# Rows of weight blocks reordered in memory, so that the k-th rows of the sixteen DMA engines follow each other

## What was changed

On the host, the 128 rows of `w_first` and of each block of `w_pairs` are reordered: of the rows for partitions 8e to 8e + 7, the j-th goes to place 16j + e in memory. The source of the transfer is described by `by_engines` as 16 x 8 rows, so that every partition still receives the row it had. `w_last` and the shared expert's weights stay as they were.

```diff
+ENGINES = 16
...
+def by_engines(part):
+
+    return part.rearrange("(j e) c -> e j c", e=ENGINES)
...
-                    sp.dma_start(weights_sb[:, v % PAIR_SLOTS], w_pairs[v]).then_inc(pair_in[v % PAIR_SLOTS], 16)
+                    sp.dma_start(weights_sb[:, v % PAIR_SLOTS], by_engines(w_pairs[v])).then_inc(pair_in[v % PAIR_SLOTS], 16)
...
-            sp.dma_start(up_of(0).rearrange("p k f -> p (k f)"), w_first).then_inc(first_up_in, 16)
+            sp.dma_start(up_of(0).rearrange("p k f -> p (k f)"), by_engines(w_first)).then_inc(first_up_in, 16)
...
-    shared = {"b2": a["L0_ffn_b2"], "w_first": w_up[0], "w_last": w_down[-1],
-              "w_pairs": np.concatenate([w_up[1:], w_down[:-1]], axis=2), "w_sh_up": w_sh_up, "w_sh_down": w_sh_down}
+    def spread(rows):
+
+        return rows.reshape(*rows.shape[:-2], ENGINES, P // ENGINES, rows.shape[-1]).swapaxes(-3, -2).reshape(rows.shape)
+
+    shared = {"b2": a["L0_ffn_b2"], "w_first": spread(w_up[0]), "w_last": w_down[-1],
+              "w_pairs": spread(np.concatenate([w_up[1:], w_down[:-1]], axis=2)), "w_sh_up": w_sh_up, "w_sh_down": w_sh_down}
```

## The computation

```python
x = x + tanh(g_xattn[0]) * L0_xattn(layernorm(x), ctx, mask)
# 8 experts, 256 -> 1024 -> 256, top 2, every expert computed
h = gelu(einsum('nd,edf->enf', x, w1) + b1)
expert_out = einsum('enf,efd->end', h, w2) + b2
x = x + tanh(g_ffn[0]) * einsum('ne,end->nd', comb, expert_out)
x = x + tanh(g_xattn[1]) * L1_xattn(layernorm(x), ctx, ctx)
# 64 experts, 256 -> 176 -> 256, top 6, every expert computed, and a shared one
h = silu(einsum('th,eih->tei', x, experts_w1))
y = einsum('tei,ehi->teh', h, experts_w2)
x = x + tanh(g_ffn[1]) * (einsum('teh,te->th', y, combine) + shared_out)
```

## Where the time went without the edit

| what | value |
|---|---|
| time, median of 3 runs | 150.77 us (150.52 to 150.87) |
| the profiled execution's own time | 151.13 us |
| its span, slowest core (core 0) | 149.2 us |
| spans of the eight cores | 147.3 to 149.2 us |
| TensorE busy | 142.0 us (95%) |
| VectorE busy | 111.0 us (74%) |
| ScalarE busy | 92.0 us (62%) |
| bytes moved by DMA | 41.74 MB, mean 280 GB/s |
| DMA packets | 6509 |
| a pair from issue to landing, median | 28.9 us |

### Profiler output for the unedited kernel

The page is one execution under the profiler, slowest core; times in us unless marked ns, Lnnn a source line. Parts: engine busy times, 40 slices in busy tenths (PEclk is TensorE's granted clock), DMA queues, the critical chain, the costliest instruction groups (busy, mean ns, idle before and its releaser), DMA issues.

```text
span 149.2 us, 2907 instructions; the slowest of 8 cores (147.3 to 149.2 us)
## 1 busy us (share of the span) xinstructions
PE 142.0 (95%) x1099; PEld 134.7 (90%) x1099; DVE 111.0 (74%) x194; ACT 92.0 (62%) x172; POOL 4.9 (3%) x14
## 2 busy tenths in 40 slices
PE   7989899999999999976999999999999999999992
PEld 8869899989999999963999999999999999999991
DVE  0647997878877879874589987786777876778762
ACT  3167876555758656907669977556776556766330
POOL 2101400000000000010100000000000000000000
DMA  5799999999999999999999999999999999600001
GB/s 122 206 283 310 325 329 347 305 336 349 316 325 362 316 340 314 327 334 336 340 321 334 345 332 332 329 321 349 327 329 323 351 338 340 246 7 0 0 4 35
DMA packets 6509, 41.74 MB, mean 280 GB/s; under 512 B 728, under 2 KB 1248, under 8 KB 1760
## 3 DMA queue, kind: packets, MB, share of 16 engines
q1 hardware_dynamic: 6336, 41.36, 84.3%
q10 hardware_dynamic: 160, 0.20, 0.4%
HBM read 41.42 MB, written 0.13 MB: 279 GB/s over the span
## 4 chain that ended last, share of the span: by engine, by line
PE 57%; DMA 31%; SPq 8%; DVE 1%; ACT 1%; issue 1%; DVEq 0%
DMA weights_sb<-in_w_pairs 31%; PE ps_up L292 30%; PE ps_o L331 14%; PE ps_o L333 7%; SPq L218 2%; SPq L227 2%; SPq L226 2%; PE ps_up L306 2%; SPq L228 1%; PE ps_o L322 1%; PE ps_o L320 1%; PE ps_o L321 1%; DVE split L590 1%; PE ps_up L436 1%; ACT split L467 1%
## 5 line engine op out<-in xcount | busy, mean ns | idle before, releaser
L292 PE MATMUL ps_up<-xt,weights_sb 128*128 128x128 f32 x592 | 72.1, 275 | 0.5 <-DMA weights_sb<-in_w_pairs 0.5
L292 PEld LDWEIGHTS ps_up<-xt,weights_sb 128*128 128x128 f32 x592 | 69.1, 192 | 1.6 <-ACT hid L489 0.7
L590 DVE TENSOR_TENSOR split<-weights_sb,split 128x1024 fp32r<-128x1024 f32 x38 | 46.4, 1221 | 6.3 <-ACT split L467 6.2
L467 ACT ACTIVATE split<-weights_sb 128x1024 fp32r<-128x1024 f32 x38 | 40.2, 1057 | 13.3 <-DMA weights_sb<-in_w_pairs 13.3
L331 PE MATMUL ps_o<-split,hid_hi 128*128 128x512 f32 x84 | 31.8, 413 | 0.0
L600 DVE TENSOR_TENSOR hid_lo<-hid,hid_hi 128x512 fp32r<-128x512 f32 (+1 forms) x38 | 26.0, 685 | 1.0 <-ACT hid_hi L477 0.5
L500 ACT ACTIVATE act_sb<-ps_up 128x512 f32<-128x512 f32 x21 | 12.6, 598 | 18.8 <-PE ps_up L292 18.8
L661 DVE TENSOR_TENSOR hid<-act_sb,comb_t 128x512 f32<-128x512 f32 x21 | 14.5, 692 | 12.5 <-ACT act_sb L500 12.5
L333 PE MATMUL ps_o<-split,hid_lo 128*128 128x256 f32 x84 | 23.4, 279 | 0.0
L489 ACT ACTIVATE hid<-ps_up,packed 128x128 f32<-128x128 f32 x60 | 17.1, 368 | 6.4 <-PE ps_up L292 6.4
L320 PE MATMUL ps_o<-split,hid_hi 128*128 128x256 f32 x68 | 20.4, 300 | 0.0
(11 more groups left out here) (146 smaller groups left out, 82.4 us busy)
## 6 DMA issues: line engine op xcount, KB each, us to landing
weights_sb<-in_w_pairs SPq DMA_DIRECT2D x37, 1024.0 KB, 28.9
sh_up_sb<-in_w_sh_up SPq DMA_DIRECT2D x1, 768.0 KB, 31.6
weights_sb<-in_w_first SPq DMA_DIRECT2D x1, 512.0 KB, 6.3
weights_sb<-in_w_last SPq DMA_DIRECT2D x1, 512.0 KB, 24.7
sh_down_sb<-in_w_sh_down SPq DMA_DIRECT2D x1, 384.0 KB, 31.2
packed<-in_pack ACTq DMA_DIRECT2D x1, 190.0 KB, 3.1
packed<-in_pack SPq DMA_DIRECT2D x1, 128.0 KB, 2.9
out_x<-x_rows SPq DMA_DIRECT2D x1, 128.0 KB, 1.8
```

The costliest lines, as they stand in the source:

```text
L292: m = nc.tensor.matmul(dst[:, c * S:(c + 1) * S], up_of(v)[:, k, c * P:(c + 1) * P], (xr_t if v == 0 else xt)[:, k, :], start=k == 0, stop ...
L467: nc.scalar.activation(split[:, v % SPLIT_SLOTS, 0, :], down_of(v), ACT.Copy).then_inc(w_hi, 1)
L590: nc.vector.tensor_tensor(split[:, slot, 1, :], down_of(v), split[:, slot, 0, :].bitcast(F32), ALU.subtract).then_inc(w_lo, 1)
```

## A guess before measuring

The prediction took TensorE to bound the kernel, with load arrival mattering only at the layer change and one early pair. A 2% faster stream gains the slowest core about 1.0 us: 150.77 - 1.0 = 149.8 us, range 148.6 to 151.7.

## On the chip

Change in run time: +33.2%.

The changed kernel takes 200.59 us (median of 6 runs, 199.24 to 203.7) against 150.71 us (149.96 to 150.89). Runs in which the cores of one half of the chip took over 1% longer than the other half's at a lower granted clock, or which lay over 1.5% above the fastest of their kernel, are left out of ratios: by the others it takes 1.332 times the time before, 95% interval 1.326 to 1.337. The prediction was 149.8 us; the sign was wrong, and the size by far.

The account below looks back on a forecast made before the run.

Parts of the forecast that it names:

- the change moves no byte and adds no packet: Whole load stream: the amount of data and the number of packets were claimed to stay the same; no time given.
- the change alters which addresses the engines read at the same moment: DMA load stream: claimed as what the change does; the text said nothing showed the size of that.
- the whole sum: Slowest core: 150.77 - 1.0 = 149.8 us, the gain coming from earlier pairs at the layer change and early on.
- A rise of the rate by 2%: Load stream: pair 16 lands 1.3 us earlier; core 0 gains some 1.0 us there, perhaps 0.3 early; slowest core about 1.0.
- the stream ran at its limit before the change: Load stream, about 8 to 127 us: sixteen DMA engines busy at 305 to 362 GB/s, so claimed at its limit.
- The rival: Reads that follow each other meet in memory: stream falls 2%, pair 16 lands 1.3 us later, about 152.3 us; slower 0.26.
- TensorE sets the end: Kernel end: TensorE busy 142.0 of 149.2 us, hardly ever waiting for a load; its one pair wait is 0.5 us.
- the stream's pace no longer matters: After the layer change: the stream is some six pairs ahead, so its pace was claimed not to matter; no time given.
- The wait at the layer change: ScalarE's split of pair 16 delays `xn` about 2 us; TensorE waits 1.4 us, and `score_c` is held some 0.5 more.

## Looking back

### Why the prediction was wrong

The main cause, outright: describing the source of each transfer as 16 x 8 rows, instead of 128, lowered its rate (222 instead of 326 GB/s with transfers alone on core 0), and the load stream of the kernel fell from about 330 to about 228 GB/s on the slowest core. A kernel that had been bound by TensorE became bound by its loads, 200.59 against 150.71 us. One run shows that it is the description and not the order in memory: with the rows of memory put back in the old order (one unused row behind every eight) and only the 16 x 8 description kept, the kernel still took 199.63 us. Transfers alone point to the side that is written: on core 0 the 16 x 8 source ran at 222 GB/s into all 128 partitions, at 312 into 16 partitions that start at 32 in steps of four, at 204 into 16 that start at 0 in the same steps, and at 111 into 16 neighbours.

The author's reading is that the description changes which partitions are written at the same moment, and that some writes are then in each other's way. It is inferred from these rates. How the rows of a transfer are dealt to the sixteen DMA engines, and why some partitions together are written more slowly than others, is not shown: the trace names neither the engine nor the partition of a packet.

Point by point:

- That the change moves no byte and adds no packet: right. Bytes (41.74 MB) and packets (6509) are the same in both traces.
- That the change alters which addresses the engines read at the same moment: no trace shows which engine reads what, and this is the step that failed. It was taken for the whole effect of the change, and the writing side was put at nothing without a reason. The new description of the source also lowered the rate, by the reading above through where the rows are written. The reordering in memory, on which the whole sum was built, is worth nothing that was measured here: 199.63 us without it against 200.59 us with it, in the same description.
- A rise of the rate by 2%, worth 1.0 us: it was guessed from slices that reached 362 GB/s, and no run shows it. The rate dropped by 31% (228 against some 330). The row of slices was also read a little wide: the rates of 305 to 362 GB/s begin at about 11 us, not 8, as the slice between ran at 283; nothing hangs on it.
- That the stream ran at its limit before the change: this was read from the busy DMA engines, which do not show it, as they were just as busy at 111 GB/s in the transfers alone. The rate bears it out: transfers of the old form alone ran at 324 to 338 GB/s on the eight cores, about as in the kernel.
- The rival, that reads which follow each other collide, so that the stream falls by 2% and the time becomes 152.3 us: it has the sign of the outcome by luck, as its fall of the rate is 2% instead of 31%, and no run shows its cause: with the old order in memory restored (one unused row behind every eight), the time stayed at 199.63 us.
- That TensorE sets the end, and that behind the layer change the stream's pace no longer matters, as it is some six pairs ahead: true of the kernel before, whose stream brought a pair about as fast as TensorE used one (1 MB at 330 GB/s is some 3.2 us; TensorE began an up product every 3.17 us, as at 83.16, 86.33 and 89.50 us on core 0). There the last weight landed 17.3 us before the end, which covers a stream that is a few per cent slower. At 228 GB/s it landed 56.1 us later (188.0 against 131.9 us), the lead was gone, and TensorE waited 14 times for a pair, 13.3 us in all, and 17.7 us for hidden values whose high part stood behind late splits in ScalarE's queue.
- The wait at the layer change was read rightly, in that ScalarE's split of pair 16 holds up `xn`: ScalarE's wait for that pair grew from 4.08 to 7.46 us. It is a small part of 50 us.

Part of the loss wore off on some cores: in the profiled execution one core went from 227 to over 300 GB/s within 60 us and ended at 172.0 us, while another stayed at 225 to 231 and set the time at 199.9 us. It may be that engines drift apart in their rows until their writes are less in each other's way; no trace shows it. Extra rows meant to set engines four rows apart gave 240 to 292 GB/s on the eight cores, against 225 to 236 with eight, which fits; but the changed kernel without extra rows had 226 to 272 at the same time after its start as the first of these, six cores lower and two higher. So why the loss wears off is not settled.

### What to carry to other kernels

Before a transfer's access pattern is rearranged, ask what it changes on both sides, what is read and what is written. Here a new outer dimension of the source alone (16 instead of 128), with the destination described as before, took a third of the rate (222 instead of 326 GB/s in transfers alone). Keep the 128 partitions as the outer dimension on both sides unless a run shows the other form to be as fast, and test a new order of memory apart from a new description. A DMA share of 100% does not tell a fast stream from a slow one: it was 1.00 at 326 GB/s and 1.02 at 111. Compare the GB/s.

### What the runs showed of the hardware that was not expected

Where a transfer's rows were written set its rate, with the source described in one way throughout: on the eight cores 296 to 328 GB/s into sixteen partitions in steps of four from 32 on, 203 to 205 into sixteen in steps of four from 0 on, 110 to 112 into sixteen neighbours. Why these sets differ is not shown.

And the whole stream was slow while a handful of rows was sent to few partitions: with 96 extra rows of 8 KB, brought into the kernel before at its start in transfers to at most twelve partitions each, the rate on core 0 was 96 to 110 GB/s in three slices of 4.1 us (213 in the slice before), and the kernel took 166.07 us against 149.34.
